# Expert weights split on ScalarE and VectorE, GpSimd left with the scattered additions, first rows loaded first

### Which function is being tuned?

```python
scores = jnp.einsum('bsd,de->bse', x, gate_w) + gate_b
probs = jax.nn.softmax(scores, axis=-1)
topk_vals, topk_idx = jax.lax.top_k(probs, 2)          # of 4 experts
mask = jnp.sum(jax.nn.one_hot(topk_idx, 4), axis=-2)
masked = probs * mask
masked = masked / (jnp.sum(masked, axis=-1, keepdims=True) + 1e-09)
h = gelu(jnp.einsum('bsd,edh->ebsh', x, w1) + b1[:, None, None, :])   # hidden 1536
y = jnp.einsum('ebsh,ehd->ebsd', h, w2) + b2[:, None, None, :]
out = jnp.einsum('bse,ebsd->bsd', masked, y)
```

### What does the change do?

ScalarE rounds the weights (in place of VectorE), and VectorE forms their remainder (in place of GpSimd). GpSimd issues nothing but the scattered additions, each tile's as soon as its sums are there. For the first tile, the rows' load is issued ahead of the first weights; its three 128-column groups are turned in three PSUM banks (`px` and two of `pd`), not one after the other in `px`; VectorE splits the first rows before the second block's weights.

```diff
@@ -1814,9 +1814,15 @@
         LAG = 2
         XTURN = 6
 
+        def turn_home(i, c):
+
+            return pd[:, c] if i == 0 and c else px
+
         with nc.Block() as block:
             @block.sync
             def _(sp):
+                weights_of = [None]
+
                 def load_tile(i):
 
                     e = sp.value_load(tile_e[0:1, i:i + 1], min_val=0, max_val=EXPERTS - 1)
@@ -1828,6 +1834,8 @@
                         sp.wait_ge(b2_gated, BEFORE[i - 1])
                     sp.dma_start(xr[:, i % 2, 0:SUBS[i]], xg[bass.ds(b, ROWS[i] // UNIT)].rearrange("a (s p) c -> p (a s) c", p=P)
                                  ).then_inc(xr_in[i % 2], 16)
+                    if i == 0:
+                        load_weights(0)
                     sp.dma_start(b1e[:, i % 2], b1[:, bass.ds(e, 1), :].rearrange("p e m -> p (e m)")).then_inc(b_in[i % 2], 16)
                     sp.dma_start(b2e[:, i % 2], b2[bass.ds(e, 1), :].broadcast_to([P, C])).then_inc(b_in[i % 2], 16)
 
@@ -1843,8 +1851,6 @@
                     sp.dma_start(stage[:, j % SRING, CT:2 * CT].rearrange("p t n -> p (t n)"),
                                  w2[one].rearrange("e k n -> (e k) n")[q * P:(q + 1) * P, :]).then_inc(w_in[j % SRING], 16)
 
-                weights_of = [None]
-                load_weights(0)
                 load_tile(0)
                 for j in range(1, SRING):
                     load_weights(j)
@@ -1856,11 +1862,6 @@
 
             @block.gpsimd
             def _(pool):
-                def split_w(j):
-                    pool.wait_ge(w_hi, j + 1)
-                    pool.tensor_tensor(wr[:, LO, j % WRING], stage[:, j % SRING], wr[:, HI, j % WRING].bitcast(F32),
-                                       ALU.subtract).then_inc(w_lo, 1)
-
                 def scatter_add(i):
 
                     pool.wait_ge(summed, BEFORE[i + 1])
@@ -1870,21 +1871,17 @@
                         pool.indirect_dma_start(out, bass.IndirectOffsetOnAxis(ap=ids[:, i % 2, t:t + 1], axis=0),
                                                 yo[:, i % 2, t, :], None, compute_op=ALU.add).then_inc(added, 16)
 
-                for j in range(NJ):
-                    split_w(j)
-                    if j >= HT and j % HT == 6:
-                        scatter_add(j // HT - 1)
-                scatter_add(TILES - 1)
+                for i in range(TILES):
+                    scatter_add(i)
 
             @block.tensor
             def _(pe):
                 def turn_tokens(i, c):
                     pe.wait_ge(xr_in[i % 2], 16 * (i // 2 + 1))
-                    if i * CT + c >= 1:
-
+                    if i >= 1:
                         pe.wait_ge(x_lo, i * CT + c)
                     for t in range(SUBS[i]):
-                        mm = pe.matmul(px[:, t * P:(t + 1) * P], xr[:, i % 2, t, c * P:(c + 1) * P], ident[:],
+                        mm = pe.matmul(turn_home(i, c)[:, t * P:(t + 1) * P], xr[:, i % 2, t, c * P:(c + 1) * P], ident[:],
                                        start=True, stop=True, is_transpose=True)
                     mm.then_inc(x_turned, 1)
 
@@ -1932,7 +1929,7 @@
                     if i >= 2 and c == 0:
 
                         act.wait_ge(up, HT * (i - 1))
-                    act.activation(xb[:, i % 2, HI, c, 0:ROWS[i]], px[:, 0:ROWS[i]], ACT.Copy).then_inc(x_hi, 1)
+                    act.activation(xb[:, i % 2, HI, c, 0:ROWS[i]], turn_home(i, c)[:, 0:ROWS[i]], ACT.Copy).then_inc(x_hi, 1)
 
                 def gate_b2(i, t):
                     act.wait_ge(gated, 2 * (i + 1))
@@ -1940,9 +1937,18 @@
                         act.wait_ge(summed, BEFORE[i - 1] + t + 1)
                     act.activation(b2g[:, t], b2e[:, i % 2], ACT.Copy, scale=gt[:, i % 2, t:t + 1]).then_inc(b2_gated, 1)
 
+                def split_w(j):
+                    act.wait_ge(w_in[j % SRING], 32 * (j // SRING + 1))
+                    if j >= WRING:
+                        act.wait_ge(down, j - WRING + 1)
+                    act.activation(wr[:, HI, j % WRING], stage[:, j % SRING], ACT.Copy).then_inc(w_hi, 1)
+
                 act.activation(hs[:, 0, 0:1], ident[:, 0:1], ACT.Gelu)
+                split_w(0)
                 for c in range(CT):
                     split_x(0, c)
+                for j in range(1, AHEAD):
+                    split_w(j)
                 for j in range(NJ):
                     i, q = divmod(j, HT)
                     if q == 0:
@@ -1955,6 +1961,8 @@
                         gate_b2(i, q - 2)
                     if XTURN <= q < XTURN + CT and i + 1 < TILES:
                         split_x(i + 1, q - XTURN)
+                    if j + AHEAD < NJ:
+                        split_w(j + AHEAD)
 
             @block.vector
             def _(dve):
@@ -1966,10 +1974,9 @@
                     dve.wait_ge(g_step, stepped[0])
 
                 def split_w(j):
-                    dve.wait_ge(w_in[j % SRING], 32 * (j // SRING + 1))
-                    if j >= WRING:
-                        dve.wait_ge(down, j - WRING + 1)
-                    dve.tensor_copy(wr[:, HI, j % WRING], stage[:, j % SRING]).then_inc(w_hi, 1)
+                    dve.wait_ge(w_hi, j + 1)
+                    dve.tensor_tensor(wr[:, LO, j % WRING], stage[:, j % SRING], wr[:, HI, j % WRING].bitcast(F32),
+                                      ALU.subtract).then_inc(w_lo, 1)
 
                 def gate_tile(i):
                     dve.wait_ge(xr_in[i % 2], 16 * (i // 2 + 1))
@@ -1983,7 +1990,7 @@
 
                 def split_x(i, c):
                     dve.wait_ge(x_hi, i * CT + c + 1)
-                    dve.tensor_tensor(xb[:, i % 2, LO, c, 0:ROWS[i]], px[:, 0:ROWS[i]], xb[:, i % 2, HI, c, 0:ROWS[i]].bitcast(F32),
+                    dve.tensor_tensor(xb[:, i % 2, LO, c, 0:ROWS[i]], turn_home(i, c)[:, 0:ROWS[i]], xb[:, i % 2, HI, c, 0:ROWS[i]].bitcast(F32),
                                       ALU.subtract).then_inc(x_lo, 1)
 
                 def sums(i):
@@ -1996,10 +2003,10 @@
                                                  in1=b2g[:, t], op0=ALU.mult, op1=ALU.add).then_inc(summed, 1)
 
                 split_w(0)
+                for c in range(CT):
+                    split_x(0, c)
                 split_w(1)
                 gate_tile(0)
-                for c in range(CT):
-                    split_x(0, c)
                 for j in range(2, AHEAD):
                     split_w(j)
                 for j in range(NJ + LAG):
```

### What did one profiled run look like?

The page is one execution under the profiler, slowest core; times in us unless marked ns, Lnnn a source line. Parts: engine busy times, 40 slices in busy tenths (PEclk is TensorE's granted clock), DMA queues, the critical chain, the costliest instruction groups (busy, mean ns, idle before and its releaser), DMA issues. The chain is left out here.

```text
span 3582.9 us, 68052 instructions
## 1 busy us (share of the span) xinstructions
PE 3260.6 (91%) x25604; PEld 2416.3 (67%) x25604; DVE 1931.3 (54%) x3746; ACT 1514.6 (42%) x3145; POOL 1627.2 (45%) x1264
## 2 busy tenths in 40 slices
PE   7968999898999999999969999999679999999997
PEld 6934666665656666665654665656568889888987
DVE  5234656565666656664644434344545555655557
ACT  2125656565565655562623554545422222222221
POOL 0004536363646464552622333443545555554555
PEclk9977999999999999997988999999889999999998
DMA  5367373645547373732431001110244544454454
GB/s 189 127 167 200 96 190 112 164 135 148 139 145 167 116 177 97 189 94 50 123 81 36 27 28 37 52 39 34 88 131 114 137 125 126 119 131 122 113 136 110
DMA packets 344837, 413.28 MB, mean 115 GB/s; under 512 B 87336, under 2 KB 306200, under 8 KB 341456
## 3 DMA queue, kind: packets, MB, share of 16 engines
q1 hardware_dynamic: 330336, 382.30, 37.4%
q0 software_dynamic: 14176, 26.62, 3.9%
HBM read 286.72 MB, written 150.78 MB: 122 GB/s over the span
## 5 line engine op out<-in xcount | busy, mean ns | idle before, releaser
L1861 POOL TENSOR_TENSOR wr<-stage,wr 128x768 fp32r<-128x768 f32 x228 | 430.8, 1936 | 423.2 <-DVE wr L1972 423.2
L755 POOL TENSOR_TENSOR pr<-ug,wt 128x768 f32<-128x768 f32 (+5 forms) x192 | 243.6, 1269 | 641.1 <-DVE wt L787 313.4
L1913 PE MATMUL pd<-wr,hr 128*128 128x384 f32 x2520 | 486.4, 340 | 23.0 <-DVE yo L1995 21.4
L1901 PE MATMUL pu<-xb,wr 128*128 128x512 f32 (+1 forms) x2052 | 484.5, 381 | 3.8 <-POOL wr L1861 2.4
L1913 PEld LDWEIGHTS pd<-wr,hr 128*128 128x128 f32 x2520 | 449.7, 190 | 46.4 <-issue 28.1
L910 ACT ACTIVATE pt<-ptp 128x512 f32<-128x512 f32 x512 | 274.6, 588 | 358.8 <-PE ptp L649 358.6
L794 DVE CUSTOM_DVE_ANT_0 pr<-ps_s,pr 128x1024 f32<-128x1024 f32 x256 | 312.9, 1224 | 185.9 <-PE ps_s L636 176.1
L1953 ACT ACTIVATE hs<-pu,b1e 128x512 f32<-128x512 f32 (+1 forms) x228 | 149.3, 655 | 619.6 <-PE pu L1901 618.9
L1901 PEld LDWEIGHTS pu<-xb,wr 128*128 128x128 f32 x2052 | 366.4, 191 | 63.4 <-POOL wr L1861 2.6
L751 POOL TENSOR_TENSOR pr<-ug,wt 128x32 f32<-128x32 f32 (+5 forms) x192 | 244.8, 1275 | 275.9 <-PE rtp L664 275.9
L896 ACT ACTIVATE pr<-pr,nmax 128x1024 f32<-128x1024 f32 x256 | 295.8, 1155 | 125.5 <-DVE nmax L794 119.5
(11 more groups left out here) (245 smaller groups left out, 5424.7 us busy)
## 6 DMA issues: line engine op xcount, KB each, us to landing
stage<-in_w SPq DMA_DIRECT2D x456, 192.0 KB, 2.6
ug<-us SPq DMA_DIRECT2D x1024, 60.0 KB, 2.1
us<-kk SPq DMA_DIRECT2D x96, 480.0 KB, 2.5
xg<-blank SPq DMA_DIRECT2D x132, 196.0 KB, 3.0
tvx<-tve SPq DMA_DIRECT2D x120, 192.0 KB, 3.3
xr<-xg SPq DMA_DIRECT2D x16, 784.0 KB, 4.4
qg<-qs SPq DMA_DIRECT2D x128, 96.0 KB, 2.8
us<-pt SPq DMA_DIRECT2D x16, 480.0 KB, 2.7
```

What stands on the lines that cost most here:

```text
L1861: pool.tensor_tensor(wr[:, LO, j % WRING], stage[:, j % SRING], wr[:, HI, j % WRING].bitcast(F32), ALU.subtract).then_inc(w_lo, 1)
L1901: mm = pe.matmul(pu[:, j % RING, 0:ROWS[i]], wr[:, a, j % WRING, c, :], xb[:, i % 2, b, c, 0:ROWS[i]], start=(n == 0), stop=(n == 3 * CT - 1))
L1913: mm = pe.matmul(pd[:, t, 0:C], hr[:, a, j % RING, t * P:(t + 1) * P], wr[:, b, j % WRING, CT:2 * CT, :], start=(q == 0 and n == 0), stop= ...
```

### How long did it take before?

| | before |
|---|---|
| median of the runs | 3583.69 us |
| profiled execution, its own time | 3584.6 us |
| its span | 3582.9 us |
| granted TensorE clock, mean | 0.955 |
| TensorE busy | 3260.6 us (91%) |
| VectorE busy | 1931.3 us (54%) |
| ScalarE busy | 1514.6 us (42%) |
| GpSimd busy | 1627.2 us (45%) |
| VectorE's rounding of weights (L1972) | 228 x 558 ns |
| GpSimd's remainder of weights (L1861) | 228 x 1936 ns |
| VectorE's cast of the hidden block, 128x512 and 128x256 (L2012) | 816 and 803 ns |

### What happened to the run time?

New time over old: 0.9959, so close to no change.

The kernel with the change takes 3568.51 us (median of 13 runs, 3559.59 to 3581.33), the kernel before on the same chips 3582.83 us (13 runs, 3571.22 to 3591.83). The ratio is 0.9959, interval 0.9946 to 0.9972: 14.3 us faster, between 10 and 19.

The account below looks back on a forecast made before the run. TensorE was taken to bound the long tiles, and VectorE, held up by GpSimd, the short ones until the change makes TensorE the limit there. Gains of 20 + 5 + 2 = 27 us off 3583.7 give 3557 us, range 3546 to 3570.

Parts of the forecast that it names:

- two means: Short 256-row tiles: VectorE's hr subtraction at 1021 ns against 419 ns for xb, read as VectorE and GpSimd shutting each other out.
- 28 us a tile and 2 us at each boundary, 90 us for three in place of some 110: Three 256-row tiles at the end: TensorE becomes the limit once GpSimd's subtractions go; gain 20 us.
- the forecast had 2.3: Hidden block of a short tile: TensorE needs 1.18 us for nine up products and 1.1 for six down, 2.3 us.
- The start: Start of the expert stage: rows first and three banks bring TensorE's first product from 2621.33 to about 2616; gain 5 us.
- The long tiles: Sixteen 512-row tiles: TensorE sets the pace, the moved splits fit in ScalarE's room; gain 2 us in all.
- The way to a slower end: All 228 blocks: rounding on ScalarE delays GELUs, TensorE waits 0.1 us each, short tiles gain little; 3600 us, slower at 0.03.
- 20 + 5 + 2: Whole kernel: gains of 20 us in the short tiles, 5 at the start, 2 in the long tiles; 27 us.

### Why was the prediction right in direction and 13 us too large?

The kernel became 14.3 us faster (3582.83 to 3568.51 us) where 27 were forecast; the time lies in the forecast range of 3546 to 3570 us, near its slow end.

**Main cause: GpSimd no longer shuts VectorE out in the three short tiles.** Before, a subtraction or cast of VectorE between rows in SBUF that met GpSimd's 1.85 us subtraction stood until it was over. The forecast read this from two means, 1021 ns for one subtraction and 419 ns for another of the same shape. It is shown by three numbers: with GpSimd's subtraction moved to VectorE, the scattered additions issued earlier for it and nothing else changed, the hidden block's subtraction fell from 1021 to 430 ns and the short tiles from 113.1 to 102.2 us; with the whole change they take 99.6; with a GpSimd subtraction that nobody reads put beside the whole change, it rose to 930 ns and the kernel by 144 us. What the move of the rounding to ScalarE brought beyond that is in the short tiles 2.6 us, in single profiles whose equal pieces differ by up to 1.5. The lost VectorE time cost TensorE twice: of the 13.6 us that the short tiles gained, 6.3 are waits of TensorE, and 7.2 the same products at a higher mean clock (0.93 granted in place of 0.89).

The Trainium skill, page "SBUF — State Buffer", section "Who interferes with whom", says that VectorE and GpSimd share one pair of ports, that an operation of VectorE with two inputs in SBUF contends with a GpSimd operation that reads SBUF, that copies and casts can contend as well, and that the second to issue fully blocks. The traces agree: beside a GpSimd subtraction, 1.97 us in place of 0.43 for the two-input subtraction (before), and with the GpSimd subtraction that nobody reads 1.61 in place of 0.29 for the cast and 0.42 us, no delay, for the subtraction with one input in PSUM.

**The step that failed: "28 us a tile and 2 us at each boundary, 90 us for three in place of some 110".** The mechanism was right and the size of the boundaries was not. Three short tiles took 113.1 us before and 99.6 after: 13.6 us gained, not 20. A block did fall to 2.11 us, where the forecast had 2.3, from a row of 1.18 us for nine up products that stood right behind a wait of 2.55 us; in steady blocks the nine take 1.07. But against 6 us for the three boundaries TensorE waited 13.8: 2.76, 5.22 and 1.54 us at the switches for the last tile's sums (3.41, 4.40 and 3.86 before), and 4.3 us for the turns of the next rows, which the forecast did not name (4.6 before).

Behind the first two switches stand ScalarE's waits of 4.46 and 4.84 us for weights: SyncE's load of the next rows waits for the last GELU of the tile before, and the weights queued behind it wait with it. In a long tile of 4.2 us per block the four blocks of lead cover most of that, in a short tile of 2.1 us they do not; the faster short tiles ran into it. With this load asked for four blocks later all three waits for sums were 1.54 us and the short tiles took 91.9 us. So 7.7 us of the expected gain went there. That 91.9 comes so near the forecast 90 is in part luck: 36 blocks at 2.11 us are 76 us, not 84, and the remaining 16 us are more than the 6 us that the forecast had for the boundaries. The row that announced it was in the chain of waits before: weight loads of 4.6 to 7.1 us at tile switches, among them those issued at 3457.57 and 3498.23 us, just where the short tiles begin and change:

```profile
3457.57 5.81 DMA stage<-in_w
...
3498.23 4.64 DMA stage<-in_w
```

**The start: 5 us forecast, 5.1 measured.** Relative to the begin of the stage, the first product came 6.6 us sooner (17.5 us before, 11.0 after), and the first 27 took 9.27 us in place of 7.80. The forecast counted the first product's gain alone, and that the sum met it is in part luck. The windows show where the rest went: from 2624 to 2626 us the granted clock was still 0.50 (1.2 GHz) after, and TensorE did 6 instructions, where it was 0.92 before:

```profile
2624.00:2626.00 2.00, 2.00 (x9) 1.63 (x8) 0.14 (x1) 0.69 (x1) 1.68 (x1) 0.92 0.37 109
```

In both kernels TensorE had stood still before its first turn of rows, 25.26 us before and 23.59 after. The reordering alone gave 6.9 us, with 7.85 us for the 27 products. How much of the slower 27 belongs to the change is not shown: with the old start and the remainder moved to VectorE they took 8.74.

**The long tiles: 2 us gain forecast, 2.0 us lost.** The forecast's reason, that ScalarE had room for the rounding, spoke for no loss and not for a gain. TensorE was full at 98.66 of 100 us and stayed so at 98.25. What changed is the switch: TensorE's waits for the last tile's sums rose from 9.7 to 11.8 us over the long tiles. The order of the program makes it plausible, though no run takes it alone: VectorE's sums stand behind the weights' remainder, which now stands behind ScalarE's rounding (958 + 843 ns in place of 558). With the remainder alone moved to VectorE, and the rounding still there, they were 13.4. With the later load of the rows they fell to 7.8, so the hold of the weights has a part in them too; how the 2 us divide stays open.

**The way to a slower end**, GELUs delayed behind ScalarE's rounding in every block, did not come: in the steady blocks of the short tiles a block passes in 2.11 us. ScalarE's order did hurt at the switches, where a rounding waited for its load with the next GELU behind it.

In sum the forecast had 20 + 5 + 2; the traces have 13.6 + 5.1 - 2.0, and 0.2 at the end: 16.9 us, in the interval of the timed 10 to 19.

### What carries over to other kernels?

When the same operation on the same shape has two means in one profile, look at what the neighbour engine does in the longer ones: here VectorE's lost time was GpSimd's subtraction, and taking it off GpSimd shortened the short tiles by 10.9 us even when VectorE had to do it itself (7.2 of these were lost again at the start and in the long tiles). When a stage becomes faster, ask what was hidden by its old pace: a load whose issue waits for the end of the last tile, in one queue with the next weights, cost about 4 us in sixteen tiles at 4.2 us a block and 7.7 us in three at 2.1. Sum a forecast for short tiles from all the waits at their switches, not from the blocks alone, and price the products behind a wait at the clock that the rows show there.

### What did the hardware show that was not expected?

The exclusion works both ways: the GpSimd subtraction that nobody reads took 2.54 us when it was issued 0.11 us behind VectorE's subtraction of the weights (3645.24 after 3645.13 us, 0.96 us long), and 1.84 us at 3480.45 us, where it came first and VectorE's subtraction of 128x512, 0.16 us behind it, took 2.22; its mean of 228 is 2333 ns, where GpSimd's subtraction before had 1936. VectorE's subtraction with one input in PSUM (128x256) was not lengthened: 419 ns before, 417 after, and 0.42 us in the middle of a GpSimd subtraction.
